# The last Mamba tile of a fused kernel: another order of residual, norm, gate weights and gate products, and no state behind the last chunk

## The chip, the cores and the metric

The program runs on one core of one Trainium2 chip. The metric is the device time of the whole program in microseconds. Three runs of the kernel before gave 927.58, 927.77 and 929.04 us; the median is 927.77 us.

## The reference

The input is x, 2 sequences of 1024 tokens with 512 features. What is computed, cut to what matters here:

```python
x = x + layernorm(block_a(layernorm(x)))      # block_a: Mamba2 and a gated MLP
x = x + layernorm(block_b(layernorm(x)))      # block_b: mixing of 4 streams, Sinkhorn

# block_a
h = res + mamba2(rmsnorm(res) , ...)          # chunks of 128 tokens, 4 heads
#   per chunk: Y = (C B^T * decays) X dt + C S * exp(cs) + D x ;  y = Y * silu(z);  out = y @ w_out.T
#   S_next = g * S + (B * dec_end * dt)^T X   # the state that the next chunk starts from
h2 = rmsnorm(h)
mlp = silu(h2 @ gate_w.T) * (h2 @ up_w.T) @ down_w.T      # 1792 hidden features
return h + mlp
```

The state S of a chunk is read by the next chunk alone; after the last chunk of a sequence nothing reads it.

## The kernel before, in words

The program has two phases with a barrier of all engines between them. The first runs the Mamba part over 8 tiles of 256 tokens (`NA`), each two chunks of 128 (`CA`). The second runs over 8 tiles of 14 hidden blocks each (`NJ`) and does the MLP: a gate product, an up product and a down product per block on TensorE, with the streams' work of the second half of the reference laid between them by a planner with fixed due times.

Every matmul of the large weights is made from split operands: `hi` is the value rounded to the fp32r format, `lo` the rest, and three products (hi hi, lo hi, hi lo) are summed. ScalarE makes each `hi` by a cast, VectorE each `lo` by a subtraction. A gate product (`mlp_product`, line 170) is 12 matmuls of 128x256: 4 parts of the contraction by 3 pairs.

Each engine runs its own list of instructions in the order in which the code writes them, and waits at semaphores. A chunk goes through these steps: `scan_in` on TensorE (lines 1111 to 1125: transposes of x and B, cumulative sums, scores), `exp_cs` on ScalarE (546), `differences` on VectorE (838), `decays` on ScalarE (551), `decay_scores` on VectorE (847 makes `wk`, the weights of the state; 852 the decayed scores), `x_weighted` on ScalarE (558, from `wk`), `scan_out` on TensorE (1134 and 1136 give y, 1141 the chunk's new state from `xw`), `state_update` on VectorE (875, 887), `y_plus_dx` and `y_gate` on VectorE (863, 868), `y_high` on ScalarE (575), `y_low` on GpSimd (430), `out_proj` on TensorE (1151, 12 matmuls of 128x512), `residual` on VectorE (895), `square_sum` on ScalarE (582), `h_rms` on GpSimd (436, 439), `h2_norm` on VectorE (900), `h2_transpose` on TensorE (1168), `h2t_copy` on ScalarE (593), and a store by SyncE (337, 339).

`scan_out` of a chunk and `out_proj` write the same PSUM bank, so `scan_out(m, 1)` waits for `residual(m, 0)` (`h_ready`), which reads the out-projection of the chunk before it.

In the first seven tiles the next tile's in-projection fills TensorE between these steps. The last tile (m = 7, written out by hand at the end of each engine's list) has no next tile. There the first 10 (`HEAD`) gate products of the MLP's tile 0 are laid between the steps instead: `early_gates(i0, i1)` on TensorE, `gate_high` on ScalarE (601) and `gate_low` on VectorE (963) for their weights, and `early_silu` on ScalarE (605) for their results. Gate product i goes to one of two PSUM banks, so from i = 2 on it waits until silu i-2 has read that bank; and it waits for `gate_low` of its own block.

Behind the barrier TensorE goes on with gate products 10 to 13, then up and down products. SyncE loads `dn_raw`, the down weights, in a ring of 3; for the first MLP tile each block's `lo` part is computed and also stored to `down_lo_scr`. `next_down(w)` on SyncE stores block w's part, waits for down product w and for that store, and then loads block w+3.

## Time and profile before

| | |
|---|---|
| median of three runs | 927.77 us |
| the profiled execution | 927.04 us |
| its span, first to last instruction | 925.0 us |
| mean granted TensorE clock | 0.944 |
| TensorE matmul busy | 795.1 us (86%) |
| VectorE busy | 782.0 us (85%) |
| ScalarE busy | 435.0 us (47%) |
| GpSimd busy | 161.7 us (17%) |

Times within the trace are microseconds from the first instruction. The barrier between the phases is at about 324.6 us. The columns of the rows are explained where each kind first stands; a bracket at a row's end tells how long the engine sat idle just before it, and what ended that.

### The profile page before, as it was taken

Reading aid. Unit: us, or ns where it says so; the run is one execution under the profiler, and the core shown is the slowest. Engines: PE = TensorE matmul, PEld = TensorE weight load, DVE = VectorE, ACT = ScalarE, POOL = GpSimd, SP = SyncE. Lnnn points to the kernel's source line nnn. Section 1 sums busy time; section 2 is a strip of 40 time slices with the busy share of each in tenths; the row PEclk is TensorE's granted clock in tenths of the full one; section 3 lists DMA queues with packets and bytes.
Section 4 is the critical chain, followed back from the end, with each engine's and each line's share of the span. In section 5 each row is a group of like instructions: output and inputs, shape, how many; then the busy total and the mean of one; then the engine's idle time right before and its main releaser. Section 6 shows DMA issues by size and latency. Waiting matters only on the chain.

```text
span 925.0 us, 18172 instructions
## 1 busy us (share of the span) xinstructions
PE 795.1 (86%) x5480; PEld 713.3 (77%) x5480; DVE 782.0 (85%) x3806; ACT 435.0 (47%) x1125; POOL 161.7 (17%) x286
## 2 busy tenths in 40 slices
PE   7799999999997897999999999999999999991000
PEld 7688788788785786899999999989999899980000
DVE  6898888888887456658899899899899899999987
ACT  6456556556557444332232641651562643633263
POOL 2223123123112000100100200100122121221233
PEclk9899999999999999999999999999999999995555
DMA  8102011011016054542322332324365453532454
GB/s 326 64 24 69 1 70 68 0 68 45 3 43 250 35 173 122 148 156 58 104 59 68 104 103 62 101 69 126 88 142 148 94 126 115 115 69 47 80 99 94
DMA packets 40629, 86.38 MB, mean 93 GB/s; under 512 B 4832, under 2 KB 7520, under 8 KB 40032
## 3 DMA queue, kind: packets, MB, share of 16 engines
q1 hardware_dynamic: 34064, 73.58, 24.6%
q0 software_dynamic: 6480, 11.80, 7.7%
q8 instruction: 37, 0.61, 0.3%
q14 instruction: 48, 0.39, 0.1%
HBM read 57.31 MB, written 16.25 MB: 80 GB/s over the span
## 4 chain that ended last, share of the span: by engine, by line
PE 40%; DVE 14%; ACT 4%; DMA 4%; issue 2%; POOL 0%; SPq 0%; POOLq 0%; DVEq 0%; ACTq 0%
PE bank L170 26%; PE bank L2508 12%; DMA down_lo_scr<-dn_lo 2%; DVE colv L1856 2%; DVE colv L1859 2%; DVE pm L1862 2%; DVE rowv L1849 2%; DVE pm L1852 2%; DVE rowv L1846 1%; ACT prod L2401 1%; DMA dn_raw<-in_down_w 1%; PE bank L2532 1%; PE bank L2522 1%; DVE ybr L1895 1%; ACT L2333 1%
## 5 line engine op out<-in xcount | busy, mean ns | idle before, releaser
L170 PE MATMUL bank<-h_hi,up_hi 128*128 128x256 f32 x448 | 128.8, 287 | 4.2 <-DVE up_lo L1495 4.2
L170 PE MATMUL bank<-h_hi,gate_hi 128*128 128x256 f32 x448 | 127.9, 285 | 1.5 <-ACT th_early L2333 0.8
L170 PE MATMUL bank<-h_lo,up_hi 128*128 128x256 f32 x448 | 126.7, 283 | 0.0
L170 PE MATMUL bank<-h_hi,up_lo 128*128 128x256 f32 x448 | 126.6, 283 | 0.0
L170 PE MATMUL bank<-h_hi,gate_lo 128*128 128x256 f32 x448 | 125.4, 280 | 0.0
L170 PE MATMUL bank<-h_lo,gate_hi 128*128 128x256 f32 x448 | 124.9, 279 | 0.0
L2340 ACT CAST g_hi<-th 128x256 fp32r<-128x256 f32 x100 | 40.5, 405 | 138.0 <-DVE th L1534 135.6
L1077 PE MATMUL bank<-u_hi,win_hi 128*128 128x256 f32 x320 | 98.5, 308 | 3.4 <-DVE u_lo L753 1.6
L2333 ACT ACTIVATE th<-bank 128x256 f32<-128x256 f32 x100 | 38.3, 383 | 120.5 <-PE bank L170 119.3
L2508 PE MATMUL bank<-dn_hi,g_hi 128*128 128x512 f32 x224 | 90.1, 402 | 2.9 <-DVE g_lo L1542 2.6
L1077 PE MATMUL bank<-u_hi,win_lo 128*128 128x256 f32 x320 | 91.1, 285 | 0.0
L170 PEld LDWEIGHTS bank<-h_hi,up_hi 128*128 128x128 f32 x448 | 85.3, 190 | 7.4 <-DVE up_lo L1495 7.2
L1077 PE MATMUL bank<-u_lo,win_hi 128*128 128x256 f32 x320 | 91.0, 284 | 0.0
L170 PEld LDWEIGHTS bank<-h_hi,gate_hi 128*128 128x128 f32 x448 | 84.4, 188 | 6.0 <-ACT th_early L2333 1.0
L2508 PE MATMUL bank<-dn_lo,g_hi 128*128 128x512 f32 x224 | 88.4, 395 | 0.0
L2508 PE MATMUL bank<-dn_hi,g_lo 128*128 128x512 f32 x224 | 87.8, 392 | 0.0
L170 PEld LDWEIGHTS bank<-h_hi,gate_lo 128*128 128x128 f32 x448 | 84.2, 188 | 4.1 <-issue 0.5
L170 PEld LDWEIGHTS bank<-h_lo,up_hi 128*128 128x128 f32 x448 | 85.6, 191 | 0.0
L170 PEld LDWEIGHTS bank<-h_hi,up_lo 128*128 128x128 f32 x448 | 85.4, 191 | 0.1
L170 PEld LDWEIGHTS bank<-h_lo,gate_hi 128*128 128x128 f32 x448 | 84.2, 188 | 0.0
L1856 DVE TENSOR_REDUCE colv<-pm 128x8 f32<-128x32 f32 x400 | 76.3, 203 | 1.9
L1859 DVE RECIPROCAL colv<-colv 128x8 f32<-128x8 f32 x400 | 74.4, 197 | 1.9
(260 smaller groups left out, 2134.6 us busy)
## 6 DMA issues: line engine op xcount, KB each, us to landing
dn_lo<-down_lo_scr SPq DMA_DIRECT2D x98, 256.0 KB, 2.7
mix<-prod POOLq DMA_DIRECT2D x32, 256.0 KB, 3.6
x_t<-in_x SPq DMA_DIRECT2D x8, 512.0 KB, 4.0
h_scr<-h SPq DMA_DIRECT2D x8, 512.0 KB, 2.6
h2t_scr<-h2t SPq DMA_DIRECT2D x8, 512.0 KB, 2.9
h_first<-h2t_scr SPq DMA_DIRECT2D x8, 512.0 KB, 4.1
hm<-h_scr SPq DMA_DIRECT2D x8, 512.0 KB, 3.6
xs<-in_x SPq DMA_DIRECT2D x8, 512.0 KB, 4.6
```

Source lines behind the costliest of these rows:

```text
L170: ins = t_.matmul(out, wv[:, j, k * P:k * P + P], hv[:, m % 2, k, :], start=(n == 0), stop=(n == 3 * KD - 1))
L1077: ins = t_.matmul(bank[:, c * TA:c * TA + TA], wv[:, k, col:col + P], uv[:, k, :], start=(n == 0), stop=(n == 3 * KD - 1))
L1846: s.done(v.tensor_reduce(row, by_row(p4), AX.X, ALU.add))
L1849: s.done(v.reciprocal(row, row))
L1852: s.done(v.scalar_tensor_tensor(by_row(p4), row_b(u), SCALE_UP, by_row(p4), ALU.mult, ALU.mult))
L1856: s.done(v.tensor_reduce(col_v(u), by_col(p4), AX.X, ALU.add))
L1859: s.done(v.reciprocal(col, col))
L1862: s.done(v.scalar_tensor_tensor(flat_i(p4), col_b(u), 1.0 if k == SINK - 1 else SCALE_UP, flat_i(p4), ALU.mult, ALU.mult))
L1895: ins = v.scalar_tensor_tensor(dst, src, wgt, dst, ALU.mult, ALU.add)
L2333: a.activation(th_of(i), b_gate[i % 2][:, 0:TA], ACT.Silu).then_inc(th_ready, 1)
L2340: a.copy(g_hi[:, q, :], th_of(i)).then_inc(gh_ready, 1)
L2508: ins = t_.matmul(b_down[t][:, :], gv[:, q, t * P:t * P + P], wv, start=(j == 0 and n == 0), stop=(j == NJ - 1 and n == 2))
```

## The change

Five things change, all at the end of the first phase and the start of the second.

1. TensorE's list for the last tile: one gate product stands before `h2_transpose(m - 1)`, one behind `scan_in(m, 1)`, one behind `out_proj(m, 0)`; three stand behind `scan_out(m, 1)` instead of four, three behind `out_proj(m, 1)` instead of two, and one behind `h2_transpose(m)` instead of two.
2. VectorE's list: in five places the subtractions for the gate weights (`gate_low`) are divided otherwise; `residual(m, 0)` stands before `gate_low(5, 8)`, and `h2_norm(NA - 1)` behind the last `gate_low`.
3. ScalarE's list: `y_high(m, 0)` stands before `exp_cs(m, 1)`, `gate_high` and `early_silu` alternate in smaller groups, the tenth silu moves behind the barrier, and `h2t_copy(m)` is the last step before the barrier.
4. The last chunk's state is no longer made: no `wk`, no `x_weighted`, no matmul of line 1141 and no `state_update` there.
5. Behind the barrier ScalarE does the silus of blocks 9, 10, 11 and 12 ahead of the first cast of down weights; before, silus 11, 12 and 13 stood behind that cast.

```diff
--- before.py
+++ after.py
@@ -681,28 +681,27 @@
                     gate_high(2, 5)
                     h2t_copy(m - 1)
                     tok_major(m, 1)
+                    y_high(m, 0)
                     exp_cs(m, 1)
-                    y_high(m, 0)
                     x_times_d(m, 1, 1)
                     decays(m, 1)
-                    x_weighted(m, 1)
                     early_silu(0)
                     early_silu(1)
-                    gate_high(5, 8)
+                    gate_high(5, 7)
+                    early_silu(2)
+                    gate_high(7, 10)
                     square_sum(m, 0)
-                    early_silu(2)
+                    y_high(m, 1)
                     early_silu(3)
-                    y_high(m, 1)
                     early_silu(4)
+                    gate_high(10, 12)
                     early_silu(5)
-                    gate_high(8, 11)
+                    gate_high(12, NJ)
                     square_sum(m, 1)
                     early_silu(6)
                     early_silu(7)
-                    gate_high(11, NJ)
+                    early_silu(8)
                     h2t_copy(m)
-                    early_silu(8)
-                    early_silu(9)
 
                 @block.vector
                 def _(dve):
@@ -844,10 +843,13 @@
                         dve.wait_ge(e_ready, m * CA + c + 1)
                         if not (isinstance(m, int) and m * CA + c == 0):
                             dve.wait_ge(xw_ready, m * CA + c)
-                        v.tensor_tensor(wk[:, :], heads(decay[:, :])[:, :, P - 1], dtv[:, q, c * H:c * H + H],
-                                        ALU.mult).then_inc(wk_ready, 1)
+                        keeps_state = not (isinstance(m, int) and m * CA + c == NA * CA - 1)
+                        if keeps_state:
+                            v.tensor_tensor(wk[:, :], heads(decay[:, :])[:, :, P - 1], dtv[:, q, c * H:c * H + H],
+                                            ALU.mult).then_inc(wk_ready, 1)
                         dve.wait_ge(g_done, m * CA + c + 1)
-                        dve.wait_ge(wk_ready, m * CA + c + 1)
+                        if keeps_state:
+                            dve.wait_ge(wk_ready, m * CA + c + 1)
                         for hh in range(H):
                             ins = v.scalar_tensor_tensor(decay[:, hh * P:hh * P + P], b_g[:, hh * P:hh * P + P],
                                                          dtv[:, q, c * H + hh:c * H + hh + 1],
@@ -981,7 +983,7 @@
                             ln_moments(m + 2)
                         if last:
                             h2_split_low(dve, v, 0)
-                            gate_low(0, 2)
+                            gate_low(0, 1)
                         if before:
                             h2_norm(m - 1)
                         dt = dt_chain(m + 1, 1 - q) if nxt else iter(())
@@ -1004,20 +1006,22 @@
                                 pass
                             xbc_silu(m + 1, 1 - q, 0)
                         if last:
-                            gate_low(2, 4)
+                            gate_low(1, 2)
                         differences(m, 1)
+                        if last:
+                            gate_low(2, 5)
                         if nxt2:
                             rms_out(m + 2, q)
                         decay_scores(m, q, 1)
+                        residual(m, q, 0)
                         if last:
-                            gate_low(4, 7)
-                        residual(m, q, 0)
+                            gate_low(5, 8)
                         if nxt:
                             xbc_silu(m + 1, 1 - q, 1)
                             for _ in conv(m + 1, 1 - q, 2):
                                 pass
-                        state_update(m, q, 1)
                         if nxt:
+                            state_update(m, q, 1)
                             xbc_silu(m + 1, 1 - q, 2)
                         y_plus_dx(m, 1)
                         y_gate(m, q, 1)
@@ -1025,7 +1029,7 @@
                             z_silu(m + 1, 1 - q, 0)
                             z_silu(m + 1, 1 - q, 1)
                         if last:
-                            gate_low(7, 10)
+                            gate_low(8, 12)
 
                     body(0, 0, False, True, True)
                     with dve.Fori(0, NA // 2 - 2) as b:
@@ -1036,9 +1040,8 @@
                     body(NA - 2, 0, True, True, False)
                     body(NA - 1, 1, True, False, False)
                     residual(NA - 1, 1, 1)
-                    gate_low(10, 12)
+                    gate_low(12, NJ)
                     h2_norm(NA - 1)
-                    gate_low(12, NJ)
 
                 @block.tensor
                 def _(pe):
@@ -1137,6 +1140,8 @@
                                             c_dec[:, hh * P:hh * P + P], start=False, stop=(hh == H - 1))
                         ins.then_inc(y_done, 1)
 
+                        if isinstance(m, int) and m * CA + c == NA * CA - 1:
+                            return
                         pe.wait_ge(xw_ready, m * CA + c + 1)
                         t_.matmul(b_cs[:, :], xb_tok[:, P:2 * P], xw[:, :], start=True, stop=True)\
                             .then_inc(st_done, 1)
@@ -1229,16 +1234,18 @@
                     scan_in(m, 1, 0, False)
                     out_proj(m - 1, 1)
                     scan_out(m, 0)
+                    early_gates(0, 1)
                     h2_transpose(m - 1)
                     scan_in(m, 1, 1, False)
-                    early_gates(0, 2)
+                    early_gates(1, 2)
                     out_proj(m, 0)
+                    early_gates(2, 3)
                     scan_out(m, 1)
-                    early_gates(2, 6)
+                    early_gates(3, 6)
                     out_proj(m, 1)
-                    early_gates(6, 8)
+                    early_gates(6, 9)
                     h2_transpose(m)
-                    early_gates(8, HEAD)
+                    early_gates(9, HEAD)
 
 
         with ExitStack() as st:
@@ -2448,11 +2455,14 @@
                             if step[0] == "mix norm":
                                 mix_norm(step[1])
 
+                    gate_silu(HEAD - 1)
                     up_high(0)
                     gate_silu(HEAD)
                     up_high(1)
+                    gate_silu(HEAD + 1)
+                    gate_silu(HEAD + 2)
                     down_high(0)
-                    for i in range(HEAD + 1, NJ):
+                    for i in range(HEAD + 3, NJ):
                         gate_silu(i)
 
                     for w in range(NI):
```

How the instructions stand now. VectorE at the last chunk's scan, from the gate weights behind `y_gate(m, 0)` to `residual(m, 0)` and what follows it; `gate_lo` is the `lo` part of one block of gate weights, `decay` the scores, `h<-bank,h` the residual. Before:

```order
L963 TENSOR_TENSOR gate_lo<-gate_raw,gate_hi 128x512 [waits gate_hi_ready] x2
L838 SCALAR_TENSOR_TENSOR decay<-bank,xb_tok,mask 128x128 [waits token_major_copied,y_done,exp_cumsum_ready,cumsum_done]
L838 SCALAR_TENSOR_TENSOR decay<-bank,xb_tok,mask 128x128 x3
L847 TENSOR_TENSOR wk<-decay,dtv 128x4 [waits x_weighted_ready,decay_exps_ready]
L852 SCALAR_TENSOR_TENSOR decay<-bank,dtv,decay 128x128 [waits state_weights_ready,scores_done]
L852 SCALAR_TENSOR_TENSOR decay<-bank,dtv,decay 128x128 x3
L963 TENSOR_TENSOR gate_lo<-gate_raw,gate_hi 128x512 [waits gate_hi_ready] x3
L895 TENSOR_TENSOR h<-bank,h 128x512 [waits block_a_stored,out_projection_done]
L875 SCALAR_TENSOR_TENSOR state<-state,ecs,bank 128x128 [waits c_decayed_ready,chunk_state_done]
L875 SCALAR_TENSOR_TENSOR state<-state,ecs,bank 128x128 x3
L887 TENSOR_SCALAR state<-state,keep 128x512 [waits state_before_reset]
```

Now:

```order
L965 TENSOR_TENSOR gate_lo<-gate_raw,gate_hi 128x512 [waits gate_hi_ready]
L837 SCALAR_TENSOR_TENSOR decay<-bank,xb_tok,mask 128x128 [waits token_major_copied,y_done,exp_cumsum_ready,cumsum_done]
L837 SCALAR_TENSOR_TENSOR decay<-bank,xb_tok,mask 128x128 x3
L965 TENSOR_TENSOR gate_lo<-gate_raw,gate_hi 128x512 [waits gate_hi_ready] x3
L854 SCALAR_TENSOR_TENSOR decay<-bank,dtv,decay 128x128 [waits scores_done,x_weighted_ready,decay_exps_ready]
L854 SCALAR_TENSOR_TENSOR decay<-bank,dtv,decay 128x128 x3
L897 TENSOR_TENSOR h<-bank,h 128x512 [waits block_a_stored,out_projection_done]
L965 TENSOR_TENSOR gate_lo<-gate_raw,gate_hi 128x512 [waits gate_hi_ready] x3
L865 TENSOR_TENSOR y<-bank,xd 128x512 [waits out_projection_done,x_times_d_ready,y_done]
L870 TENSOR_TENSOR y<-y,zs 128x512 [waits y_plus_dx_ready]
L965 TENSOR_TENSOR gate_lo<-gate_raw,gate_hi 128x512 [waits gate_hi_ready] x4
```

The three subtractions ahead of the residual (`x3`) now stand ahead of the decayed scores and the next three behind the residual; `wk` and the five rows of the state are gone.

TensorE from the last matmul of `out_proj(m, 0)`, or of the gate product behind it, through `scan_out(m, 1)`. Before:

```order
L1151 MATMUL bank<-wout_lo,y_hi 128x512
L1151 MATMUL bank<-wout_hi,y_lo 128x512
L1134 MATMUL bank<-decay,xb_tok 128x512 [waits h_ready,state_updated,c_decayed_ready,decayed_scores_ready]
L1136 MATMUL bank<-c_dec,state 128x128 x4
L1141 MATMUL bank<-xw,xb_tok 128x512 [waits x_weighted_ready]
L170 MATMUL bank<-h_hi,gate_hi 128x256 [waits gate_lo_ready,gate_silu_ready]
```

Now:

```order
L170 MATMUL bank<-h_hi,gate_lo 128x256
L170 MATMUL bank<-h_lo,gate_hi 128x256
L1137 MATMUL bank<-decay,xb_tok 128x512 [waits h_ready,state_updated,c_decayed_ready,decayed_scores_ready]
L1139 MATMUL bank<-c_dec,state 128x128 x4
L170 MATMUL bank<-h_hi,gate_hi 128x256 [waits gate_lo_ready,gate_silu_ready]
L170 MATMUL bank<-h_hi,gate_lo 128x256
L170 MATMUL bank<-h_lo,gate_hi 128x256
```

A gate product now stands between the out-projection and the matmul that waits for `h_ready` (a residual), and the matmul on `xw` is gone.

ScalarE from the second h2t copy of the last tile over the barrier. `th_early` is a silu, `up_hi` and `dn_hi` are casts of up and down weights. Before:

```order
L593 ACTIVATE h2t<-bank,ln_sb 128x256 [waits block_a_stored,h2_transposed]
L593 ACTIVATE h2t<-bank,ln_sb 128x256
L605 ACTIVATE th_early<-bank 128x256 [waits gate_product_done] x2
L308 UNCONDITIONAL_BRANCH
L2309 UNCONDITIONAL_BRANCH [waits barrier_Pool_Activation_PE_DVE_SP_release]
L2317 CAST up_hi<-up_raw 128x512 [waits up_load0_done]
L2333 ACTIVATE th_early<-bank 128x256 [waits gate_product_done]
L2317 CAST up_hi<-up_raw 128x512 [waits up_load1_done]
L2321 CAST dn_hi<-dn_raw 128x512 [waits down_slot0_loaded]
L2333 ACTIVATE th_early<-bank 128x256 [waits gate_product_done]
L2333 ACTIVATE th<-bank 128x256 [waits gate_product_done] x2
```

Now:

```order
L593 ACTIVATE h2t<-bank,ln_sb 128x256 [waits block_a_stored,h2_transposed]
L593 ACTIVATE h2t<-bank,ln_sb 128x256
L308 UNCONDITIONAL_BRANCH
L2316 UNCONDITIONAL_BRANCH [waits barrier_Pool_Activation_PE_DVE_SP_release]
L2340 ACTIVATE th_early<-bank 128x256 [waits gate_product_done]
L2324 CAST up_hi<-up_raw 128x512 [waits up_load0_done]
L2340 ACTIVATE th_early<-bank 128x256 [waits gate_product_done]
L2324 CAST up_hi<-up_raw 128x512 [waits up_load1_done]
L2340 ACTIVATE th_early<-bank 128x256 [waits gate_product_done]
L2340 ACTIVATE th<-bank 128x256 [waits gate_product_done]
L2328 CAST dn_hi<-dn_raw 128x512 [waits down_slot0_loaded]
L2340 ACTIVATE th<-bank 128x256 [waits gate_product_done]
```

No silu stands between the copy and the barrier any longer, and four stand ahead of the first `dn_hi`.

## Rows read from the trace of the kernel before

**Rows 1.** Stretches: length, busy of PE, PEld, DVE, ACT, POOL; PEclk; DMA share; GB/s.
```profile
298.50:302.00 3.50, 0.13 (x1) 0.16 (x2) 1.89 (x3) 2.56 (x7) 0.00 (x0) 1.00 0.00 0
302.00:306.00 4.00, 4.00 (x13) 2.71 (x13) 0.00 (x0) 0.37 (x2) 0.00 (x0) 0.57 0.02 4
332.00:376.00 44.00, 37.61 (x233) 31.88 (x231) 27.21 (x61) 19.23 (x39) 0.00 (x0) 1.00 0.42 127
376.00:820.00 444.00, 440.95 (x3153) 411.82 (x3152) 394.48 (x2370) 181.69 (x495) 55.14 (x115) 1.00 0.39 104
```

**Rows 2.** Timeline of PE, last Mamba tile: start, us, instruction, idle before it.
```profile
285.07 1.10 PE L1134 MATMUL bank<-decay,xb_tok 128*128 128x512 f32 x2 [1.32 <-DVE h L895]
286.89 1.02 PE L1141 MATMUL bank<-xw,xb_tok 128*128 128x512 f32 x2
289.45 1.09 PE L1168 MATMUL bank<-ident,h 128*128 128x128 f32 x8 [1.54 <-DVE h L900]
290.57 0.30 PE L1111 MATMUL bank<-ident,xbc 128*128 128x128 f32 x1
...
295.61 0.40 PE L1151 MATMUL bank<-wout_hi,y_hi 128*128 128x512 f32 x1
...
298.11 0.39 PE L1151 MATMUL bank<-wout_hi,y_lo 128*128 128x512 f32 x1
301.87 1.73 PE L1134 MATMUL bank<-decay,xb_tok 128*128 128x512 f32 x2 [3.37 <-DVE h L895]
...
305.11 1.28 PE L1141 MATMUL bank<-xw,xb_tok 128*128 128x512 f32 x2
...
306.34 0.28 PE L170 MATMUL bank<-h_hi,gate_lo 128*128 128x256 f32 x1
...
320.02 1.09 PE L1168 MATMUL bank<-ident,h 128*128 128x128 f32 x8 [2.50 <-DVE h L900]
...
324.65 0.35 PE L170 MATMUL bank<-h_hi,gate_hi 128*128 128x256 f32 x1 [0.73 <-PEq L308]
...
329.91 0.38 PE L170 MATMUL bank<-h_hi,gate_hi 128*128 128x256 f32 x1 [0.81 <-ACT th_early L2333]
```

**Rows 3.** Timeline of DVE, the same tile.
```profile
287.32 1.28 DVE L963 TENSOR_TENSOR gate_lo<-gate_raw,gate_hi 128x512 fp32r<-128x512 f32 x2
...
299.72 1.29 DVE L963 TENSOR_TENSOR gate_lo<-gate_raw,gate_hi 128x512 fp32r<-128x512 f32 x2 [1.99 <-ACT gate_hi L601]
300.93 0.68 DVE L895 TENSOR_TENSOR h<-bank,h 128x512 f32<-128x512 f32 x1
...
318.48 0.69 DVE L963 TENSOR_TENSOR gate_lo<-gate_raw,gate_hi 128x512 fp32r<-128x512 f32 x1 [2.43 <-ACT gate_hi L601]
319.09 0.88 DVE L900 TENSOR_SCALAR h<-h,rh 128x512 f32<-128x512 f32 x2
```

**Rows 4.** Timeline of ACT and of POOL, the same tile.
```profile
297.23 1.28 ACT L605 ACT_TABLE_LOAD   x1
...
323.96 0.38 ACT L605 ACTIVATE th_early<-bank 128x256 f32<-128x256 f32 x1 [1.02 <-PE bank L170]
...
294.58 1.29 POOL L425 TENSOR_TENSOR c_dec<-xbc,ecs 128x512 f32<-128x512 f32 x1
...
316.56 0.69 POOL L439 TENSOR_TENSOR rh<-msq,halfc 128x2 f32<-128x2 f32 x1
```

**Rows 5.** All 16 of line 847: ns min/median/max, start of first and last.
```profile
L847 DVE TENSOR_TENSOR wk<-decay,dtv x16: 152/153/919, 41.3 to 295.0; 128x4 f32<-128x4 f32 x16
```

**Rows 6.** Chain of waits: one gate product, and the first load behind the barrier.
```profile
388.14 1.40 PE bank L170 x12
...
324.60 4.33 DMA dn_raw<-in_down_w
```

**Rows 7.** Timeline of SP, last store before the barrier, and fourth load behind it.
```profile
322.31 0.33 SPq L339 DMA_DIRECT2D h2t_scr<-h2t  x1
...
336.20 0.33 SPq L2141 DMA_DIRECT2D dn_raw<-in_down_w  x1
```

## The prediction

> **What bounds the kernel now.** I first split the span into stretches [rows 1]. From 376 to 820 us TensorE is busy 440.95 of 444 us: whatever reaches that stretch earlier ends earlier. The 44 us before it, the first MLP tile, hold 37.61 us of TensorE work, so something else paces them. In the last Mamba tile the timeline of PE [rows 2] shows where TensorE stands still: 1.54 us before 289.45 and 2.50 us before 320.02, each ended by the norm (L900), 3.37 us before 301.87, ended by the residual (L895), 0.73 us at the barrier and 0.81 us before 329.91, ended by a silu. VectorE's timeline [rows 3] shows why two of them are so long. The residual at 300.93 could have run at 298.50, when the out-projection was done (298.11 + 0.39), but two gate-weight subtractions stood ahead of it, and these had waited 1.99 us for a cast on ScalarE, which came behind a table load [rows 4]. The norm at 319.09 stood behind a subtraction that had waited 2.43 us for a cast; its scale was ready at 317.25 (316.56 + 0.69) [rows 4].
>
> The 3.37 us cost more than themselves. After them the granted clock was 0.57 over 302 to 306, which is the 1.2 GHz level for nearly all of that stretch [rows 1]; after the 1.54 and 2.50 us it stayed up. From the start of L1134 to that of L1141 takes 1.82 us at full clock (285.07 to 286.89) and 3.24 us after the fall (301.87 to 305.11) [rows 2].
>
> **The change part by part.** All times are read off TensorE, since all of it is before TensorE's full stretch. A gate product is 1.40 us [rows 6].
>
> (a) Gate product 0 ahead of the first transposes. Its weights are ready when one subtraction is done, at 287.32 + 0.68 = 288.00 (0.69, or 0.68, is one L963 of [rows 3], the pair takes 1.28). TensorE is free at 287.91. It runs 288.06 to 289.46, and the transposes start where they did. The norm comes 0.6 us earlier than before, so it is in time. A product of 1.40 us leaves the critical path: 1.4. Bounds: 0.7 (it is late by half) to 1.5 (the whole gap).
>
> (b) Gate product 2 between out-projection and scan_out(m, 1). The scan starts at 290.57 as before and lasts 2.2 us (290.57 to 295.61 less two products of 1.40); one gate product follows instead of two, so the out-projection starts at 294.2 instead of 295.61 and, being 2.9 us long to its last result (295.61 to 298.50), ends at 297.1. y_high stands before exp_cs now and is out by 292.5, y_low by 293.9, so that its operand is there. exp_cs is later by 0.25 us, and with it the differences, but they were held by two subtractions before, where one is now; the exp of the decays still comes by 294.9. Gate 2 needs silu 0: the x_weighted copies and the wait for wk are gone ahead of the table load, which moves from 297.23 to about 294.9, so silu 0 is done at 296.5. Gate 2 runs 297.0 to 298.4. Behind the decay differences VectorE makes three subtractions (1.9 us), the scores (1.1 us) and the residual.
>
> Here two engines meet. The wk product, 0.15 us in the median, took 0.92 once, in this tile [rows 5], and it ended as GpSimd's c_dec did (294.58 + 1.29) [rows 4]. In the new order the first of the three subtractions meets the same c_dec, now at 293.85 to 295.15, and would be held from 294.1 to then: it costs about 1.0 us of VectorE. The scores are then done at 298.1 and the residual at 298.7: scan_out starts at 298.7, 0.25 us after gate 2. That is what is left of 3.37 us; 3.1 saved. Bounds: 2.2 (another such collision of 0.92) to 3.4. The Trainium skill, SBUF — State Buffer, its part headed "The single rule", says that a VectorE instruction with two SBUF inputs and a GpSimd one that reads SBUF exclude one another, the later one blocked until the first is done. By that rule, the trace agrees with 0.92 against 0.15; if there were no such lock, the residual would be out at 297.8 and the wait nothing, so the time would be 0.25 less.
>
> (c) The clock. With no idle of over 0.3 us before it, scan_out runs at full rate, and the matmul on xw is gone. From 301.87 to the first gate row at its pace (306.34 less 0.12) it took 4.35; without the state it is 1.82 and 0.1 to drain: 1.9. Saved 2.4. At full clock the state matmul itself was worth 0.95 of this (L1141, 1.02 in flight). Bounds: 0.9 (the clock falls all the same, 1.5 more) to 2.5. The five state rows and wk on VectorE only free VectorE: y_plus_dx now waits for y alone.
>
> (d) The tail of the tile. y_done comes at 300.7, y_gate ends at 302.2, y_high at 302.85, y_low by 304.65 (with a wait of 0.4 for a subtraction, by the same meeting). Gates 3, 4 and 5 hold TensorE until 304.8, so the out-projection starts at once. It ends at 307.6; residual, square sum, the two GpSimd steps and the norm take about 3.8 us from there, with GpSimd held up 0.35, and end by 311.4. Three gate products (4.2 us) now stand there, till 311.7; before, there were two. The 2.50 us go: 2.5 saved, bounds 1.0 (silu 6 stands behind the square sum on ScalarE; if that comes late gate 8 slips and the transposes with it) to 2.5.
>
> (e) The barrier. The last to arrive before was ScalarE with its tenth silu (323.96 + 0.38 [rows 4]), 0.31 ahead of TensorE's first row behind it. Now ScalarE ends with the h2t copy and SyncE with its store (0.33 [rows 7]); transposes at 311.75, copy done at 314.0, store 314.35, release 314.65; TensorE's own gate 9 ends at 314.4. The gap falls from 0.73 to about 0.3: 0.4 saved, bounds 0 to 0.5.
>
> So the barrier comes 1.4 + 3.1 + 2.4 + 2.5 + 0.4 = 9.8 us earlier; followed engine by engine as above it is 324.65 - 314.65 = 10.0. I take 9.9.
>
> (f) Behind the barrier. Gate 13 waited 0.81 us for silu 11, which stood behind the first cast of down weights, and that behind a load of 4.33 us [rows 6]. Now silus 11 and 12 stand ahead of it; gates 10 to 13 and the first up product run through. The first cast is later by 0.35 us, or by one or two when the h2t store, issued only 0.3 us before the barrier and not 2.3 us, is still moving; but in TensorE's list six products (8.4 us) stand ahead of the first down product, which needs it, and cast and subtraction take 1.3 us behind a load of 4.33, so there is cover of some 1.5 us even then. The first MLP tile is paced by the ring of SyncE, and that chain starts when down product 0 is done (load at 336.20 [rows 7]). It moves up with the products: 0.8 saved, bounds 0 (cover gone) to 0.8. Nothing in the ring is issued before the barrier, so nothing holds it back to an absolute time.
>
> The sum: 9.9 + 0.8 = 10.7 us. The profiled execution took 927.04, so 916.3; the median of the runs is 0.73 above that execution, so 917.1 us on the scale of the medians. The bounds of the terms add up to 0.7 + 2.2 + 0.9 + 1.0 + 0 + 0 = 4.8 and 1.5 + 3.4 + 2.5 + 2.5 + 0.5 + 0.8 = 11.2, so 916.6 to 923.
>
> **Rivals.**
> A. A new wait takes the place of an old one. Gate products between the steps make each step depend on ScalarE's order: silu, cast, square sum and copy are all in one list, and gate 5 or 8 late by the length of a cast group pushes the out-projection or the transposes. For it: ScalarE is the reason of the waits in [rows 3]. Against it: my walk through the list leaves 0.3 us or more at each. If one of the gaps comes back at half size (1.2 to 1.7 us) and the clock falls again (1.5), the saving is 7.5: 920.3.
> B. The transfers eat the end. The 0.8 us of (f) goes and the ring's start slips by another 1 us: 917.1 + 1.8 = 918.9. For it: the load took 4.33 us already with the store 2 us older; against it: the cover.
> C. The change does not reach the end: the ring of the first MLP tile, with 6.4 us of TensorE idle in it (44 - 37.61), swallows it. It would need a transfer or step tied to a time before the barrier; I find none. 927.8.
> D. Slower. TensorE enters the first MLP tile without the pause it had, its waits there fall otherwise, and one of them is long enough to bring the clock down as the 3.37 us did. Each us of full-clock work done at half clock costs one more. That decides from 10.7 us of the 37.61 us on; with 12 of them the time is 929. Against it: the clock there is 1.00 throughout.
>
> **How the numbers follow.** Forecast 917.1: 0.68, its own range 916.0 to 918.3. B 0.12, A 0.14, C 0.03, D 0.03. What this kernel's measurement can tell from no change is about 0.2%, 1.9 us. Faster therefore takes the forecast, B and A, 0.94; same 0.03, slower 0.03. The range has to hold the forecast, B and most of A, and half a microsecond below the sum of the best bounds: 915.8 to 920.5.
>
> **What would show it.** In the profile after: no idle of over 0.5 us before the matmul on decay nor before either set of transposes; a granted clock of 1.00 through the tile; the table load at about 295; the first subtraction behind the differences about 1.7 us long instead of 0.68; the first row behind the barrier at 314 to 315; no wait of gate 13 on a silu; the ring's first reload 10.8 us behind the barrier and not 11.6. It is wrong if the barrier comes at 315.5 or later, or if the stretch from barrier to the 376 us point (51.4 us) grows.

## The result, and the profile after

The changed kernel took 914.77 us in the median (914.04 to 916.61, 4 runs), the kernel before 928.39 us in the same comparison (927.58 to 929.04, 4 runs). The ratio is 0.9852 with a 95% interval of 0.9829 to 0.9875, so 13.7 us less by the ratio. The forecast was 917.1 us in a range of 915.8 to 920.5: the sign is right, the size is not, and the time lies 1.0 us below the range.

The chip's answer to the walk through the last tile is in the timeline of PE of the changed kernel (start, us, instruction, idle before it):

```profile
284.29 1.10 PE L1137 MATMUL bank<-decay,xb_tok 128*128 128x512 f32 x2 [1.36 <-DVE h L897]
...
288.86 1.03 PE L1173 MATMUL bank<-ident,h 128*128 128x128 f32 x8
...
293.33 0.44 PE L1156 MATMUL bank<-wout_hi,y_hi 128*128 128x512 f32 x1
...
298.11 1.10 PE L1137 MATMUL bank<-decay,xb_tok 128*128 128x512 f32 x2 [0.43 <-DVE h L897]
299.04 1.05 PE L1139 MATMUL bank<-c_dec,state 128*128 128x128 f32 x8
...
311.08 1.04 PE L1173 MATMUL bank<-ident,h 128*128 128x128 f32 x8
...
314.10 0.35 PE L170 MATMUL bank<-h_hi,gate_hi 128*128 128x256 f32 x1 [0.58 <-PEq L308]
```

Against [rows 2]: the waits of 1.54, 2.50 and 0.81 us are gone, 3.37 has become 0.43, 0.73 has become 0.58. The first row behind the barrier stands at 314.10 and not at 324.65.

The busy time in stretches (PE, PEld, DVE, ACT, POOL; then granted clock, DMA share, GB/s) of the changed kernel, for the four microseconds in which [rows 1] has a clock of 0.57, and for TensorE's full stretch:

```profile
302.00:306.00 4.00, 4.00 (x29) 3.68 (x28) 2.05 (x4) 3.30 (x8) 1.63 (x1) 1.00 0.00 0
...
320.00:364.00 44.00, 38.14 (x236) 32.33 (x234) 27.44 (x62) 19.58 (x39) 0.00 (x0) 1.00 0.46 140
364.00:808.00 444.00, 441.08 (x3155) 412.19 (x3155) 394.25 (x2371) 181.79 (x496) 55.50 (x116) 1.00 0.39 104
```

TensorE's full stretch is as it was, only 12 us earlier, and the clock is up through the tile.

To see where the time goes, one needs marks that every version has. I use SyncE's DMA issues: the first load of up weights (before any changed instruction), the first load behind the barrier, the first reload of the down ring, and the first load of the second MLP tile's `dn_lo`. Of the kernel before, the first and second stand here; the reload is in [rows 7]. The columns are start, us, instruction.

```profile
277.51 2.27 SPq L357 DMA_DIRECT2D up_raw<-in_up_w  x5
...
324.60 1.29 SPq L2141 DMA_DIRECT2D dn_raw<-in_down_w  x3
```

The same marks of the changed kernel, with its last store before the barrier:

```profile
276.73 2.29 SPq L357 DMA_DIRECT2D up_raw<-in_up_w  x5
...
313.32 0.33 SPq L339 DMA_DIRECT2D h2t_scr<-h2t  x1
314.06 1.44 SPq L2148 DMA_DIRECT2D dn_raw<-in_down_w  x3
...
324.56 0.33 SPq L2148 DMA_DIRECT2D dn_raw<-in_down_w  x1
```

So from the mark (the first load of up weights) to the barrier 47.09 us became 37.33: 9.76 us less, where the walk of the prediction had 9.9. From the barrier to the reload it is 11.60 before and 10.50 after: 1.10 less, where the prediction had 0.8. On this pair of profiles the mechanism is right to a quarter of a microsecond. But the pair differs by 12.9 us (927.04 and 914.14) and the medians by 13.6, and the rest was not in the sum: 0.78 us came ahead of the first load of up weights, and 1.0 us behind the ring's first reload. The experiments therefore ask two things: which edit is worth what, and whether the one profile of the kernel before was a fair one.

### The profile page after: what moved, and what is told of

It reads as the page before. It is cut to its first block, busy times and chain, and to the rows that moved or that the text cites. A ratio compares the mean times of both kernels' runs of the same rounds, so it can differ in the third digit from the quotient of the medians.

```text
span 912.4 us, 18155 instructions
## 1 busy us (share of the span) xinstructions
PE 790.9 (87%) x5478; PEld 710.9 (78%) x5478; DVE 779.6 (85%) x3800; ACT 433.4 (48%) x1121; POOL 162.5 (18%) x286
## 4 chain that ended last, share of the span: by engine, by line
PE 42%; DVE 13%; DMA 4%; ACT 4%; issue 2%; POOL 0%; SPq 0%; POOLq 0%; DVEq 0%; ACTq 0%
PE bank L170 27%; PE bank L2518 13%; DMA down_lo_scr<-dn_lo 2%; DVE colv L1863 2%; DVE colv L1866 2%; DVE pm L1869 2%; DVE rowv L1856 2%; DVE pm L1859 2%; DVE rowv L1853 2%; DMA dn_raw<-in_down_w 1%; ACT prod L2408 1%; PE bank L2542 1%; PE bank L2532 1%; DVE ybr L1902 1%; ACT L2340 1%
```

## The experiments

**The kernel before, again (e1_before_again).** No edit.

> The kernel before, unchanged, as a measure of what moves without any edit. The changed kernel measured 13.6 us less by medians where 10.7 was forecast; in the two profiles it was 0.78 us ahead before the first changed instruction was reached, because the first in-projection matmuls took 0.28 us each and not 0.41. Theory N (the excess is in good part the spread of executions): this kernel against itself shows single times that differ by 1.5 us or more, and its start at either pace. Theory R (the excess is real): times within 0.5 us of each other, and the slow start of the first in-projection again.

Measured: 926.09 us median, 923.12 to 929.22 over 12 runs, ratio 0.9989 (0.9972 to 1.0006). Identical code gives single times 6 us apart. Its span was 921.3, 3.7 less than in the profile that I had read, and its barrier stood 47.09 behind the mark, exactly as there. The reload came 10.51 behind the barrier, not 11.60, without the wait of gate 13: the first load was in time. So theory N holds for the spread, and my term (f) rested on a load that was late in the one execution that I had read.

The reason that the expectation gives for the 0.78 us is wrong. The kernel before did start its first in-projection at the lower clock (0.41 us a matmul) and the changed one did not (0.28), but at the next long wait both stand at the same place:

```profile
34.04 0.45 PE L1111 MATMUL bank<-ident,xbc 128*128 128x128 f32 x1 [4.02 <-DVE xbc L779]
...
34.07 0.30 PE L1114 MATMUL bank<-ident,xbc 128*128 128x128 f32 x1 [4.48 <-DVE xbc L778]
```

The first row is of the kernel before, the second of the changed one. The difference arises behind that wait, where the granted clock was 0.50 over 34 to 38 us and 0.83 over 38 to 42 us in the kernel before, 0.58 and 0.99 in the changed one; the next wait of the in-projection ends at 41.39 and at 40.55.

**The changed kernel, again (e2_after_again).** No edit.

> The changed kernel, unchanged. Theory N: the ratio comes to 0.987 to 0.988 (11 to 12 us), the first in-projection may start at either pace, and the reload of the down-weight ring stands 10.8 to 11 us earlier than in the kernel before once the start is taken off. Theory R: the ratio stays at 0.985 (13.6 us).

Measured: 914.88 us median, 912.97 to 918.43 over 5 runs, ratio 0.9861 (0.9834 to 0.9888), 12.9 us. Mark to barrier 37.35, barrier to reload 10.48. The ratio lies between the two theories.

**The silus behind the barrier put back (e3_cast_first).**

```diff
                     gate_silu(HEAD - 1)
                     up_high(0)
                     gate_silu(HEAD)
                     up_high(1)
-                    gate_silu(HEAD + 1)
-                    gate_silu(HEAD + 2)
                     down_high(0)
-                    for i in range(HEAD + 3, NJ):
+                    for i in range(HEAD + 1, NJ):
```

> The changed kernel with the first cast of down weights back ahead of silus 11, 12 and 13, behind the barrier (silu 9 stays first). My term (f): gate 13 waits 0.8 us for silu 11 again, and the whole rest is 0.8 us later than in the changed kernel: first reload of the ring 11.6 us behind the barrier instead of 10.5. Rival: the load lands later than before, since the h2t store is still moving, and the wait is 1.5 to 2 us. Second rival: the ring absorbs it and the end moves by less than 0.3 us.

Measured: 914.93 us median (914.2 to 917.85, 5 runs), ratio 0.9869 (0.9846 to 0.9893), the same as the changed kernel in the same comparison. In the profile ScalarE waits for the load and silu 11 stands behind the cast again:

```profile
318.46 0.62 ACT L2328 CAST dn_hi<-dn_raw 128x512 fp32r<-128x512 f32 x1 [1.23 <-DMA dn_raw<-in_down_w]
318.99 0.38 ACT L2340 ACTIVATE th_early<-bank 128x256 f32<-128x256 f32 x1
```

Gate 13 waits 0.3 us and the reload is at 11.09 behind the barrier, 0.6 later than in the changed kernel. The mechanism is there at less than half of the 0.8 us of the expectation, since the wait depends on when the load lands; nothing of it can be told in the times.

**The last state made again (e4_state_kept).** The changed order, with `wk`, `x_weighted`, the matmul and `state_update` for the last chunk.

```diff
-                        keeps_state = not (isinstance(m, int) and m * CA + c == NA * CA - 1)
+                        keeps_state = True
...
-                        if isinstance(m, int) and m * CA + c == NA * CA - 1:
-                            return
...
+                        state_update(m, q, 1)
                         if nxt:
-                            state_update(m, q, 1)
...
                     decays(m, 1)
+                    x_weighted(m, 1)
                     early_silu(0)
```

> The changed kernel with the last chunk's state made again (wk, the four copies on ScalarE, the matmul, the five state rows), all else in the new order. Theory S (the removal is worth more than its matmul, since the copies stand ahead of the table load and of silu 0, and wk now behind three subtractions): gate 2 waits about 3 us for silu 0, barrier 3.5 to 4.5 us later than in the changed kernel. Rival M: only the matmul counts, 0.95 us later.

Measured: 922.82 us median (921.73 to 924.42, 6 runs), ratio 0.9946 (0.9927 to 0.9965), 8 us above the changed kernel. Mark to barrier 44.00, 6.65 more than 37.35. Theory S has the direction and is too small, M is out. ScalarE's timeline of this kernel:

```profile
294.86 0.63 ACT L551 ACTIVATE decay<-decay 128x512 f32<-128x512 f32 x1
297.60 1.28 ACT L558 ACTIVATE xw<-xb_tok,wk 128x128 f32<-128x128 f32 x4 [2.11 <-DVE wk L849]
298.90 1.28 ACT L605 ACT_TABLE_LOAD   x1
300.19 0.66 ACT L605 ACTIVATE th_early<-bank 128x256 f32<-128x256 f32 x2
```

and TensorE's, with gate product 2, the matmuls of the scan, and a later gate product:

```profile
300.63 0.38 PE L170 MATMUL bank<-h_hi,gate_hi 128*128 128x256 f32 x1 [3.08 <-ACT th_early L605]
...
302.60 1.91 PE L1138 MATMUL bank<-decay,xb_tok 128*128 128x512 f32 x2
304.30 1.38 PE L1140 MATMUL bank<-c_dec,state 128*128 128x128 f32 x8
...
310.55 0.38 PE L170 MATMUL bank<-h_hi,gate_hi 128*128 128x256 f32 x1 [1.20 <-ACT th_early L605]
```

The copies wait 2.11 us for `wk`, the table load for the copies, silu 0 for the table load, gate 2 for silu 0; the clock falls after the pause of 3.08 us (1.91 us for the pair that takes 1.10). That wait of 3.08 us is the 3 us of theory S; the fall of the clock and a second wait for a silu, 1.20 us at 310.55, were not in it. Removing the state is worth 0.95 us as a matmul and 6.65 us in this order.

**Gate product 0 put back (e5_gate0_later).**

```diff
-                    early_gates(0, 1)
                     h2_transpose(m - 1)
                     scan_in(m, 1, 1, False)
-                    early_gates(1, 2)
+                    early_gates(0, 2)
```

> The changed kernel with gate product 0 back behind the last scan_in (next to gate product 1). My term (a): TensorE idles 0.9 to 1.5 us before the transposes again and the barrier comes 1.4 us later. Rival: the transposes, which the norm allows 0.6 us earlier now, start earlier by that, so only 0.8 us is lost.

Measured: 916.94 us median (914.84 to 918.89, 6 runs), ratio 0.9884 (0.9859 to 0.991); mark to barrier 37.51, only 0.16 more than in the changed kernel. Both theories miss. The transposes do start earlier, as the rival says:

```profile
287.51 1.02 PE L1146 MATMUL bank<-xw,xb_tok 128*128 128x512 f32 x2
289.48 1.09 PE L1173 MATMUL bank<-ident,h 128*128 128x128 f32 x8 [0.94 <-DVE h L902]
...
299.76 1.02 PE L1137 MATMUL bank<-decay,xb_tok 128*128 128x512 f32 x2
```

The idle time behind the matmul on xw is 0.94 us where [rows 2] has 1.54, since the norm now stands ahead of the second gate-weight half. The rest goes at scan_out: no wait stands there now, so the 0.43 us that the changed kernel spends on the residual take it up. One edit undone tells what it is worth beside the others, not its share of the sum. By the means of the runs (916.8 here, 915.2 for the 15 of the changed kernel) e5 is 1.7 us longer, about twice the uncertainty of that difference; if it is real, its one profile doesn't show it, and it stays open.

**The first long gap filled (e6_warm_gap).** The kernel before with extra matmuls, whose result nothing reads:

```diff
                     out_proj(m, 0)
+                    pe.wait_ge(h2t_ready, m * 2)
+                    for _ in range(24):
+                        t_.matmul(b_tp[0][:, 0:TA], gate_hi[:, 0, 0:P], h2_hi[:, 0, 0, :], start=True, stop=True)
                     scan_out(m, 1)
```

> The kernel before with 24 extra matmuls of 128x256, whose result nothing reads, behind the second last out-projection, in the gap of 3.37 us before scan_out of the last chunk. Nothing else moves: the residual still ends the gap. Theory C (the fall of the clock was worth 1.5 us by itself, as my term (c) has it): granted clock 1.00 over 302 to 306, scan_out at 1.8 us instead of 3.2, and the end 1.5 us earlier. Rival: the slower scan_out is hidden, or the gap alone was what counted, and the time is unchanged.

Measured: 923.71 us median (922.99 to 926.03, 12 runs), ratio 0.996 (0.9946 to 0.9975), 3.7 us faster. Theory C expected 1.5 us. The profile:

```profile
301.59 1.10 PE L1134 MATMUL bank<-decay,xb_tok 128*128 128x512 f32 x2 [0.57 <-DVE h L895]
302.52 1.05 PE L1136 MATMUL bank<-c_dec,state 128*128 128x128 f32 x8
...
318.11 1.71 PE L1168 MATMUL bank<-ident,h 128*128 128x128 f32 x8 [2.50 <-DVE h L900]
```

The scan runs at full clock now, 1.10 where [rows 2] has 1.73. But the transposes behind the second gap, whose wait is 2.50 us as before, take 1.71 us and not 1.09: the clock fell there instead, and the barrier stands at 47.11 behind the mark as in my profile of the kernel before. So the clock can fall after a gap of 2.50 us, which I had read off one execution as harmless.

**Both gaps filled (e9_both_gaps).** As e6, and:

```diff
                     early_gates(6, 8)
+                    for _ in range(16):
+                        t_.matmul(b_tp[0][:, 0:TA], gate_hi[:, 0, 0:P], h2_hi[:, 0, 0, :], start=True, stop=True)
                     h2_transpose(m)
```

> The kernel before with both long idle stretches of TensorE in the last Mamba tile filled: 24 extra matmuls as in e6_warm_gap, and 16 behind the gate products ahead of the last transposes; nothing reads their results. In e6_warm_gap the clock kept up through the first gap fell after the second (transposes 1.71 us and not 1.09), so its profile gained nothing, yet its timed runs lay 3.8 us under those of the kernel before. Theory V (either gap can bring the clock down, and in which executions it falls, and how long it stays, is not the same; unprofiled executions of the kernel before lose more than its profile shows): granted clock 1.00 from 280 to 325 us, the barrier 1.5 us earlier than in the kernel before, times at least 2 us lower. Rival P (the runs of e6_warm_gap were low by chance): 0 to 1.5 us lower.

Measured: 923.61 us median (922.08 to 928.19, 12 runs), ratio 0.9963 (0.9948 to 0.9978). The barrier is at 45.47, 1.62 earlier than in the profile that I had, and the clock is 1.00 throughout (compare the same stretch in [rows 1]):

```profile
302.00:306.00 4.00, 3.46 (x19) 2.53 (x20) 0.86 (x4) 0.73 (x2) 0.00 (x0) 1.00 0.01 4
318.00:324.00 6.00, 4.63 (x39) 4.26 (x38) 2.19 (x5) 3.21 (x8) 0.00 (x0) 1.00 0.45 177
```

The residual and the norm still end both gaps, as before, and the kernel before is 3.4 us faster when its clock is kept up. One fall costs 1.6 us in the profile, so one fall is not enough for it.

**Counting the falls (e10_before_third, e13_before_look, e14_before_look, e15_before_look).** The kernel before, unchanged.

> The kernel before a third time, for its profile and its distribution. Theory V: barrier 47.1 us behind the first load of up weights as in the two other profiles, or 1 to 3 us later where the clock falls at both gaps; times from 923 to 931. Theory N (the spread comes from stretches that no edit touches: the start, the ring of down weights, the seventh tile): barrier at 47.1 again, and the differences of span all in those three stretches.

> The kernel before, one more profile. Three profiles of it put the barrier 47.09, 47.09 and 48.69 us behind the first load of up weights, the third with the clock down a second time, after the 2.50 us gap. Its runs lie 3.6 us above those of the kernel with both gaps filled, whose barrier is at 45.47. Theory V2 (two falls are the usual case, and the profiles with one are the exception): 48.69. Rival: 47.09, and the other 2 us of those 3.6 have another cause. Gate 13 waits for a silu only where the first load behind the barrier takes over 4 us.

> The kernel before, a further profile: as e13. Theory V2: 48.69 in most of the three; rival: 47.09 in most.

> The kernel before, a further profile: as e13. Theory V2: 48.69 in most of the three; rival: 47.09 in most.

Measured: 928.2 us median for e10 (925.2 to 930.14, 12 runs, ratio 1.0011, 0.9995 to 1.0027); single times of 931.94, 928.02 and 928.91 us for e13, e14 and e15. The barrier stood at 48.69, 48.69, 48.70 and 49.98 behind the mark. All four have both falls. TensorE in e10:

```profile
302.51 1.10 PE L1134 MATMUL bank<-decay,xb_tok 128*128 128x512 f32 x2 [3.38 <-DVE h L895]
303.45 1.86 PE L1136 MATMUL bank<-c_dec,state 128*128 128x128 f32 x8
305.10 1.91 PE L1141 MATMUL bank<-xw,xb_tok 128*128 128x512 f32 x2
...
320.70 1.97 PE L1168 MATMUL bank<-ident,h 128*128 128x128 f32 x8 [2.50 <-DVE h L900]
```

and the clock of its two stretches, 0.69 and 0.72, where e9 has 1.00:

```profile
302.00:306.00 4.00, 3.49 (x12) 2.52 (x13) 0.26 (x1) 0.72 (x2) 0.00 (x0) 0.69 0.01 4
318.00:324.00 6.00, 3.50 (x18) 3.31 (x17) 2.69 (x5) 3.61 (x8) 0.00 (x0) 0.72 0.21 87
```

In e15 the first fall lasts longer, over all three instructions of the scan (2.05, 1.91 and 1.91 us), and the barrier is at 49.98. Theory V2 holds: of six profiles of the kernel before four have two falls, and the one that I predicted from is one of the two with a single fall. The wait of gate 13 was 0.8 us in two of the six (mine and e13), 0.2 in one (e14) and absent in three. In e14 the cast that had waited for the first load started 3.75 us behind the issue, so the 4 us of the expectation for e13 is not the limit. These profiles come from more than one chip (e13, e14 and e15 from one, e10 and e1 each from another), so whether the second fall goes with the execution or with the chip is not separated.

**The first gap filled, a second profile (e16_warm_gap_look).** No edit to e6.

> e6_warm_gap once more for its profile. Its runs lay as low as those of the kernel with both gaps filled, though its one profile showed a fall after the second gap. Theory V2: no fall there this time, barrier at 45.5 (the first profile was the exception). Rival: a fall again, barrier at 47.1.

Measured: 923.59 us, barrier at 46.84, transposes 1.97 us. The rival holds: the clock falls after the second gap here too. The times of e6 are as low as those of e9 (medians 923.71 and 923.61) though its profiles show one fall more. Both profiles of e6 reach the first load of up weights, ahead of any edit, at 277.2 us, where the six of the kernel before have 277.9 in the mean and e9 278.2. That hides some of it in the profiles; whether it does in the other runs too is open.

**The changed kernel a third time (e11_after_third).**

> The changed kernel a third time. From here to the barrier it has no idle stretch long enough to bring the clock down, so both theories have the barrier at 37.3 us behind the first load of up weights. Theory V: its times spread less than those of the kernel before, and their mean lies 12 to 13 us under it. Theory N: the same spread as before, and 10 to 11 us under it.

Measured: 914.45 us median (913.73 to 918.39, 6 runs), ratio 0.9874 (0.9851 to 0.9897), 11.7 us; barrier at 37.35. The mark-to-barrier stretch of the changed kernel was 37.33, 37.35 and 37.35 in three profiles, where the kernel before has 47.09 to 49.98. The mean lies in V's band; the spread of the times is not smaller, so in this V is wrong: the spread comes from other stretches. From the barrier's first reload to the second tile's first load the six profiles of the kernel before take 41.18 to 45.21 us and the three of the changed one 40.85 to 42.86.

**The meeting with GpSimd (e8_subs_earlier).** The changed kernel with:

```diff
-                            gate_low(1, 2)
+                            gate_low(1, 4)
                         differences(m, 1)
                         if last:
-                            gate_low(2, 5)
+                            gate_low(4, 5)
```

> The changed kernel with two of the three subtractions of gate weights moved ahead of the differences, into a stretch of 1.45 us in which VectorE is idle. It takes them away from GpSimd's c_dec, beside which the three took 2.74 us and not 1.9. Theory L (that meeting is what holds up the residual, and the residual scan_out): the wait of 0.43 us before scan_out goes, and the barrier is 0.4 us earlier; the subtractions now meet y_low instead, which is held up by 0.3 us without harm. Rival: the held y_low delays the out-projection, and the barrier moves 0.3 us later.

Measured: 915.35 us median (913.43 to 917.43, 6 runs), ratio 0.9871 (0.9845 to 0.9897); barrier at 36.81, 0.54 earlier than in the changed kernel. VectorE's timeline of the changed kernel, in which three subtractions meet `c_dec` on GpSimd and take 2.74 us:

```profile
293.47 2.74 DVE L965 TENSOR_TENSOR gate_lo<-gate_raw,gate_hi 128x512 fp32r<-128x512 f32 x3
296.14 1.11 DVE L854 SCALAR_TENSOR_TENSOR decay<-bank,dtv,decay 128x128 f32<-128x128 f32 x4
297.18 0.67 DVE L897 TENSOR_TENSOR h<-bank,h 128x512 f32<-128x512 f32 x1
```

and of e8, in which three alone take 1.89 and the one that still meets it takes 1.67:

```profile
290.50 1.89 DVE L965 TENSOR_TENSOR gate_lo<-gate_raw,gate_hi 128x512 fp32r<-128x512 f32 x3
...
293.69 1.67 DVE L965 TENSOR_TENSOR gate_lo<-gate_raw,gate_hi 128x512 fp32r<-128x512 f32 x1
```

Theory L holds up to the barrier, with 0.54 us. But the ring's first reload comes 10.95 us behind the barrier where the changed kernel has 10.48 to 10.56, so most of it is lost again by then; the times can't show so little.

**The store taken out of the ring's step (e7_ring).** The changed kernel with:

```diff
-                    def next_down(i):
-                        s = i % RING
-                        if i < NJ:
-                            sp.wait_ge(dl_ready, i + 1)
-                            sp.dma_start(lo_scr[i], dn_lo[:, s, :].bitcast(F32)).then_inc(dl_out[s], 16)
+                    def next_down(w):
+                        if w < NJ:
+                            sp.wait_ge(dl_ready, w + 1)
+                            sp.dma_start(lo_scr[w], dn_lo[:, w % RING, :].bitcast(F32)).then_inc(dl_out[w % RING], 16)
+                            if w > 0:
+                                reload(w - 1)
+                        if w >= NJ - 1:
+                            reload(w)
+
+                    def reload(i):
+                        s = i % RING
                         if i + RING < NI:
```

> The changed kernel with another order on SyncE in the first MLP tile: the store of block w's low part is issued before SyncE waits for the store of block w-1 and reloads that slot, so the store's flight of 3.4 us is no longer in every step of the ring. Theory Q (that tile is paced by the ring: one step takes 3.4 us of store and 0.4 us of issues, TensorE needs 2.8 us): steps of 2.8 to 3.2 us, TensorE idle in the tile down from 6 us to under 2, the end 4 to 6 us earlier. Rival: the loads then land too late (they are issued one block later than before) and the tile gains nothing or loses up to 3 us.

Measured: 908.68 us median (908.06 to 910.5, 5 runs), ratio 0.9804 (0.9777 to 0.983). That beats both kernels: about 6 us under the changed one. SyncE's issues in the first MLP tile now read:

```profile
324.74 0.33 SPq L2148 DMA_DIRECT2D dn_raw<-in_down_w  x1
326.43 0.32 SPq L2155 DMA_DIRECT2D down_lo_scr<-dn_lo  x1
327.56 0.33 SPq L2148 DMA_DIRECT2D dn_raw<-in_down_w  x1
329.05 0.32 SPq L2155 DMA_DIRECT2D down_lo_scr<-dn_lo  x1
330.38 0.33 SPq L2148 DMA_DIRECT2D dn_raw<-in_down_w  x1
```

These reloads are 2.82 us apart, the length of an up and a down product on TensorE, where the changed kernel, after 324.56, had 328.36, 332.53 and 336.23. (Not every step is so short: the one from 333.20 to 337.37 is 4.17 us.) TensorE is busy for 42.52 of the 44 us from 320 to 364, in the changed kernel for 38.14. The loads are one block later and still in time. Theory Q holds. The ring's stretch is 33.89 us where the changed kernel has 42.0 in the mean; 1.6 us of these 8.1 are given back behind it, and why is not shown.

**Both together (e12_ring_subs).** The diffs of e7 and e8.

> The changed kernel with both edits that gained in its profile: the store order of e7_ring and the earlier subtractions of e8_subs_earlier. If the two stretches are independent (one lies before the barrier, one behind it), the barrier is at 36.8 and the ring's stretch at 34 us, and the time is 0.5 us under e7_ring, 6 to 7 us under the changed kernel: about 908. Rival: the barrier's 0.5 us is lost again at the first load behind it.

Measured: 909.38 us median (908.2 to 910.27, 5 runs), ratio 0.9812 (0.9789 to 0.9834). The barrier is at 36.85 and the ring's stretch at 34.38 (e7: 37.38 and 33.89). So the 0.5 us gained before the barrier is lost again, in the ring and not at the first load, where the rival has it. The times of e7 and e12 can't be told apart.

## Why the prediction was wrong, point by point

**The step that failed is the price of the clock.** Term (c) prices one fall, at 1.5 us, and for the gap of 2.50 us in term (d) the prediction puts the clock at nothing, because "after the 1.54 and 2.50 us it stayed up". That was true of the one execution that was profiled. Over six profiles of the kernel before, the mark-to-barrier stretch is 47.09, 47.09, 48.69, 48.69, 48.70 and 49.98 us, a mean of 48.37, against 45.47 with both gaps filled and no fall (e9). So the fall after the 3.37 us costs 1.6 us, and 2.9 in e15; the fall after the 2.50 us, in four of the six, costs 1.6 more. The mean is 2.9 us where 1.5 stood in the sum. The change removes both gaps, and so all of it.

**Where the 12 us are.** Means over six profiles of the kernel before and three of the changed one, in us:

| stretch | before | changed | less | forecast |
|---|---|---|---|---|
| start to the first load of up weights | 277.9 | 277.8 | 0.1 | 0 |
| to the barrier | 48.4 | 37.3 | 11.0 | 9.9 |
| barrier to first reload | 11.0 | 10.5 | 0.4 | 0.8 |
| ring, to the second tile's first load | 42.8 | 42.0 | 0.8 | 0 |
| to the end | 545.6 | 545.9 | -0.3 | 0 |
| span | 925.6 | 913.6 | 12.0 | 10.7 |

All runs together give the same: 86 of the kernel before have a mean of 927.4 (standard deviation 1.8), 15 of the changed one 915.2 (1.8), a difference of 12.3 us with some 1 us of uncertainty. The first comparison, of four runs each, had 13.6; the interval of its ratio reaches from 11.6 to 15.9 us and so holds 12.3. So the real excess over the forecast is 1.3 us by the spans and 1.6 by the runs. 1.1 us of it lies in the stretch with the falls, and is 1.3 from the falls (48.37 less 47.09) less 0.15 by which the walk was too good. The ring's 0.8 us is within the spread of that stretch in identical code, 0.5 of it comes from e13 alone, and whether the change has a part in it is not shown. It happens to outweigh the 0.4 us by which (f) was too large.

The forecast of 917.1 us was 2.3 above the measured 914.77. Of this 1.6 us is the excess; 0.3 lies in the starting point, a median of 927.77 where the mean of all runs is 927.4; and 0.4 is the luck of the first four runs, whose median is that much under the mean of all 15. By that mean, 915.2, the time would still be under the range, by 0.6 us.

**(a) and (b), the transposes and the residual.** The sum of both was right (no wait, and 0.43 us where 0.25 was forecast), the division was not: e5 shows that gate product 0 alone is worth 0.16 us beside the others. 0.6 us of my 1.4 come from the norm's earlier place on VectorE, and the 0.43 us of wait for the residual would have taken up part of the rest. The meeting on VectorE was foreseen with its size: 2.74 us for the three subtractions, 0.85 more than alone, where I had 1.0. The same shows on GpSimd, whose y_low took 1.63 us and not 1.29 beside two subtractions. In the Trainium skill, SBUF — State Buffer, "The single rule", the later of the two is said to wait for the earlier; both cases agree, and e8 moved the meeting.

**The state's removal** was right in kind ("the x_weighted copies and the wait for wk are gone ahead of the table load"). I priced its matmul under (c) and its part on ScalarE only as a condition of (b). e4 gives both together, with a fall of the clock, as 6.65 us: the prediction never said what the order would cost without it.

**(d)** Right for the wait, wrong for the clock behind it. The transposes started without a wait (311.08, no bracket), and ScalarE's silu 6 was in time; the fall that follows that wait in four of six profiles of the kernel before is the part missing from the sum.

**(e)** Half right. The store did end the stretch, at 313.32 + 0.33, and the release came 0.41 us later, not 0.30; the gap is 0.58 and I had 0.3, so 0.15 us saved and not 0.4.

**(f)** Wrong as a fixed price. It is the lateness of one load, which my one profile had at 4.33 us; over six profiles the stretch behind the barrier is on average 0.4 us longer than in the changed kernel, and e3 shows nothing in the times.

**The rivals.** None came in. C is refuted by the time; B by 10.50 us from barrier to reload; A by the timeline; D by a clock of 1.00 in the first MLP tile of the changed kernel. (In e13, a profile of the kernel before, the clock fell there too: after 1.97 us of idle TensorE ran at full clock for some 1.3 us, then the granted clock was 0.50 over 364 to 372; its mean was 0.88 over 332 to 376 and the ring took 45.21 us. So the mechanism of D exists, and not in the changed kernel's three profiles.)

**The signs.** The waits, the clock of 1.00, the table load (294.24) and the first row behind the barrier (314.10) came as said; the first reload was 0.3 us earlier (10.50 us behind the barrier, not 10.8). The length of the first subtraction can't be read by itself, since the profile has the three as one row of 2.74 us. All of them are signs in the changed kernel, and none asks what the falls cost the kernel before in other executions.

**The range.** Its lower end is 0.8 us under the sum of the best bounds (916.6 less 915.8), where the text says half a microsecond. It left out that the profiled execution of the kernel before had only one of the two falls, and that identical code spreads from 923 to 932. A range from one profile needs the spread of executions on top of the bounds of the terms.

## What to carry to other kernels

The same idle gap of TensorE was followed by a lower clock in some profiles of one kernel and not in others, so read several profiles before pricing it, and close the shorter gaps too. Price a small operation by what waits behind it on its own engine (here a table load and two silus), not by its busy time. And look whether a ring of transfers waits for a store in every step: taking that wait out gained 6 us here.

## What the runs showed of the hardware

In the last Mamba tile the granted clock fell after the gap of 3.37 us in all six profiles of the kernel before, after the gap of 2.50 us in four of six, and in two of two of the kernel whose first gap was filled; after the gaps of 1.3 to 1.5 us there in none. Elsewhere it fell after shorter ones too. In e13 it fell behind 1.97 us of idle in the first MLP tile:

```profile
360.54 0.39 PE L170 MATMUL bank<-h_hi,up_hi 128*128 128x256 f32 x1 [1.97 <-DVE up_lo L1495]
...
362.97 0.80 PE L2508 MATMUL bank<-dn_hi,g_hi 128*128 128x512 f32 x1 [0.54 <-DVE g_lo L1542]
363.56 0.63 PE L2508 MATMUL bank<-dn_lo,g_hi 128*128 128x512 f32 x1
```

And ahead of the first in-projection the same 1.62 us of idle were followed by matmuls of 0.41 us in the first profile of the kernel before, and of 0.28 us in the first of the changed kernel. So the length of the last gap alone does not tell.

After a fall matmuls of 128x256 took 0.41 us and not 0.28, and one fall in the last tile delayed the barrier by 1.4 to 1.6 us, in one case (e15) by 2.9.
